# Last two fields' products on VectorE alone, and the last whole chunk of rows and the dense inputs summed later on TensorE

**Profile.** One profiled execution on the slowest core, in us unless ns is written; L12 is line 12 of the kernel. 1 busy time (PEld: TensorE's weight loads), 2 busy tenths in 40 slices (PEclk: granted clock), 3 DMA queues, 4 the chain that ended last, 5 costly groups with the idle time before them and its releaser, 6 DMA issues.

```text
span 563.9 us, 1667 instructions
## 1 busy us (share of the span) xinstructions
PE 140.9 (25%) x196; PEld 49.6 (9%) x196; DVE 419.7 (74%) x246; ACT 147.0 (26%) x349; POOL 401.2 (71%) x425
## 2 busy tenths in 40 slices
PE   0000000604354000424335000243254100071346
PEld 0000000201110000201111000111011000020111
DVE  3204299989984099998993179998993369998991
ACT  0000005213531023403451012503442011603442
POOL 6777777777777777777777777777777777777410
PEclk9999999956756555565666555575667555585676
DMA  6122322221122222221122232221112223122000
GB/s 152 13 14 13 13 13 14 13 13 14 14 12 13 13 13 13 14 13 13 14 13 14 13 14 13 13 14 13 14 13 14 13 12 14 14 13 13 3 0 1
DMA packets 18168, 8.97 MB, mean 16 GB/s; under 512 B 9568, under 2 KB 18157, under 8 KB 18157
## 3 DMA queue, kind: packets, MB, share of 16 engines
q0 software_dynamic: 13312, 6.84, 21.9%
q1 hardware_dynamic: 4846, 2.04, 1.6%
HBM read 8.85 MB, written 0.01 MB: 16 GB/s over the span
## 4 chain that ended last, share of the span: by engine, by line
POOL 63%; issue 26%; DVE 8%; PE 2%; DMA 1%; ACT 1%; DVEq 0%; POOLq 0%; ACTq 0%
POOL rows L243 63%; DVE pairs L305 4%; DVE prod L290 3%; PE ps_h L524 1%; PE ps_h L543 1%; DMA rows<-in_L_rec_tables,which 1%; DMA raw<-in_r_sparse_inputs 0%; ACT pair_rows L426 0%; DVE pair_rows L338 0%; ACT scores L460 0%; DVE pairs_T L325 0%; PE ps_end L550 0%; ACT hidden L454 0%; ACT hidden L447 0%; DVE rows_T L315 0%
## 5 line engine op out<-in xcount | busy, mean ns | idle before, releaser
L243 POOL DMA_INDIRECT rows<-in_L_rec_tables,which x416 | 393.2, 945 | 128.5 <-issue 126.5
L290 DVE TENSOR_TENSOR prod<-ps_copy,rows 128x128 f32<-128x128 f32 (+13 forms) x104 | 195.9, 1909 | 8.0 <-ACT ps_copy L392 8.0
L305 DVE TENSOR_REDUCE pairs<-prod 128x76 f32<-128x2432 f32 (+7 forms) x72 | 196.9, 2739 | 0.0
L509 PE MATMUL ps_h<-field_rows,wz 128*128 128x512 f32 x96 | 61.2, 803 | 293.1 <-ACT field_rows L403 293.1
L315 DVE STREAM_TRANSPOSE rows_T<-rows 128x512 f32<-128x512 f32 (+1 forms) x28 | 18.5, 662 | 113.8 <-DMA rows<-in_L_rec_tables,which 113.8
L392 ACT COPY ps_copy<-rows 128x128 f32<-128x128 f32 (+2 forms) x60 | 20.8, 346 | 256.6 <-DMA rows<-in_L_rec_tables,which 256.3
L524 PE MATMUL ps_h<-pair_rows,w_pair 96*128 96x512 f32 (+2 forms) x64 | 54.6, 1017 | 100.4 <-ACT pair_rows L426 79.9
L403 ACT COPY field_rows<-rows_T 32x512 f32<-32x512 f32 (+1 forms) x128 | 65.1, 509 | 44.7 <-DVE rows_T L315 43.0
L509 PEld LDWEIGHTS ps_h<-field_rows,wz 128*128 128x128 f32 x96 | 24.4, 264 | 332.7 <-issue 290.2
L426 ACT COPY pair_rows<-pairs_T 32x256 f32<-32x256 f32 (+1 forms) x96 | 33.5, 349 | 74.6 <-DVE pairs_T L325 73.5
L524 PEld LDWEIGHTS ps_h<-pair_rows,w_pair 96*128 96x128 f32 (+2 forms) x64 | 18.8, 315 | 132.9 <-ACT pair_rows L426 70.2
(11 more groups left out here) (23 smaller groups left out, 20.5 us busy)
## 6 DMA issues: line engine op xcount, KB each, us to landing
rows<-in_L_rec_tables,which POOLq DMA_INDIRECT x416, 3.4
wz<-in_L_rec_w_z SPq DMA_DIRECT2D x1, 768.0 KB, 5.8
w_pair<-in_w_low SPq DMA_DIRECT2D x1, 288.0 KB, 5.2
w_back<-in_w_high SPq DMA_DIRECT2D x1, 288.0 KB, 5.5
raw<-in_r_sparse_inputs SPq DMA_DIRECT2D x1, 156.0 KB, 2.3
w<-in_L_rec_W SPq DMA_DIRECT2D x1, 128.0 KB
dense_in<-in_r_dense_inputs SPq DMA_DIRECT2D x1, 104.0 KB, 3.6
w_pair<-in_L_rec_w_z SPq DMA_DIRECT2D x1, 64.0 KB, 5.5
```

Of the source, the lines that this page charges most:

```text
L243: nc.gpsimd.indirect_dma_start(rows[:, r % 2, f, k, :], None, table_rows, bass.IndirectOffsetOnAxis(ap=which[:, t, f:f + 1], axis=0),).the ...
L290: ins = nc.vector.tensor_tensor(products(n, s)[:, 0:tiles, at:at + g + 1, :], own.broadcast_to([P, tiles, g + 1, E]), rows[:, r % 2, 0:g + ...
L305: nc.vector.tensor_reduce(pairs[:, :, first:end], products(n, s), AX.X, ALU.add).then_inc(summed, 1)
L509: ins = nc.tensor.matmul(ps_h0[:, h, :], wz[:, j, h * P:(h + 1) * P], field_rows[:, j, :, :].rearrange("p t b -> p (t b)"), start=(j == 0) ...
```

**Timings so far.**

- time, median of 3 runs: 564.21 us (564.0 to 564.46)
- profiled execution: its own time / span: 565.71 / 563.9 us
- VectorE busy: 419.7 us (74%)
- GpSimd busy: 401.2 us (71%)
- TensorE matmul busy: 140.9 us (25%)
- ScalarE busy: 147.0 us (26%)
- mean granted clock of TensorE: 0.672
- last gather issued (timeline, start): 522.38 us
- last reduce of pairs done (timeline): 548.92 us

**Computes.**

```python
embed = tables[arange(26)[None, :], sparse_inputs]        # [2048, 26, 32]
p   = einsum('bfe,bge->bfg', embed, embed)                # symmetric in f, g
l_z = einsum('bfe,feh->bh', embed, w_z)                   # h: 256
l_p = einsum('bfg,fgh->bh', p, w_p)
l_1 = relu(concatenate([l_z + l_p + l_b, dense_inputs], -1))   # 256 + 13
h   = relu(l_1 @ W1 + b1)                                 # 128
out = sigmoid(h @ Wf + bf)
```

**Change tried.** VectorE makes all products, in all rounds; GpSimd only gathers. In every round TensorE sums chunk 5 of rows and the dense inputs after pair block 2 instead of before it (the dense inputs stood after chunk 3).

```diff
-    SHARED = NS - 2
-    HALF = K // 2
...
# in the GpSimd block, behind the gathers
-            r = ROUNDS - 1
-            for s in range(SHARED, NS):
-
-                n = NS * r + s
-                first, end = STAGES[s]
-                pool.wait_ge(landed[r][unit_of(end - 1)], DMA * K * (UNITS[unit_of(end - 1)][1] - UNITS[unit_of(end - 1)][0]))
-                pool.wait_ge(summed, n - PRODS + 1)
-                for g in range(first, end):
-                    at = pairs_before(g) - pairs_before(first)
-                    own = rows[:, r % 2, g, HALF:K, :].rearrange("p k (o e) -> p k o e", o=1)
-                    ins = nc.gpsimd.tensor_tensor(products(n, s)[:, HALF:K, at:at + g + 1, :],
-                                                  own.broadcast_to([P, K - HALF, g + 1, E]),
-                                                  rows[:, r % 2, 0:g + 1, HALF:K, :].rearrange("p f k e -> p k f e"), ALU.mult)
-                ins.then_inc(half_multiplied, 1)
...
# VectorE, multiply
-                tiles = HALF if r == ROUNDS - 1 and s >= SHARED else K
-                    own = ps_copy[:, (NU * r + u) % COPIES, g - UNITS[u][0], 0:tiles, :].rearrange("p k (o e) -> p k o e", o=1)
+                    own = ps_copy[:, (NU * r + u) % COPIES, g - UNITS[u][0], :, :].rearrange("p k (o e) -> p k o e", o=1)
-                    ins = nc.vector.tensor_tensor(products(n, s)[:, 0:tiles, at:at + g + 1, :],
-                                                  own.broadcast_to([P, tiles, g + 1, E]),
-                                                  rows[:, r % 2, 0:g + 1, 0:tiles, :].rearrange("p f k e -> p k f e"), ALU.mult)
+                    ins = nc.vector.tensor_tensor(products(n, s)[:, :, at:at + g + 1, :],
+                                                  own.broadcast_to([P, K, g + 1, E]),
+                                                  rows[:, r % 2, 0:g + 1, :, :].rearrange("p f k e -> p k f e"), ALU.mult)
...
# VectorE, add_up
-                if r == ROUNDS - 1 and s >= SHARED:
-                    dve.wait_ge(half_multiplied, s - SHARED + 1)
...
# TensorE, in every round
                 for j in range(*MOVES[0]):
                     sum_lz(r, j)
-                sum_dense(r)
                 for c in range(*PAIR_MOVES[0]):
                     sum_lp(r, c)
-                for j in range(*MOVES[1]):
+                first, end = MOVES[1]
+                for j in range(first, end - 1):
                     sum_lz(r, j)
                 for c in range(*PAIR_MOVES[1]):
                     sum_lp(r, c)
+
+                sum_lz(r, end - 1)
+                sum_dense(r)
                 sum_lp(r, TAIL)
```

More of the change, by code:

```diff
@@ L169, in pnn_kernel @@
         summed = sem("summed")
-        half_multiplied = sem("half_multiplied")
         rows_turned = sem("rows_turned")
@@ L189, in pnn_kernel @@
         FIELD_END = [next(g for g in range(NF) if pairs_before(g + 1) >= end) for end in PAIR_END]
-        def products(n, s):
-            first, end = STAGES[s]
-            return prod[:, n % PRODS, 0:K * stage_pairs(s) * E].rearrange("p (k n e) -> p k n e", k=K, e=E)
         block = ctx.enter_context(nc.Block())
@@ L276, in indices, with products @@
                                                op0=ALU.max, op1=ALU.add).then_inc(which_made, 1)
+            def products(n, s):
+                first, end = STAGES[s]
+                return prod[:, n % PRODS, 0:K * stage_pairs(s) * E].rearrange("p (k n e) -> p k n e", k=K, e=E)
             def multiply(r, s):
```

**Estimate beforehand.** Bound: VectorE's gapless last-round chain, then TensorE's last block, hidden layer 1 and logit; earlier rounds, GpSimd's gathers. 564.2 + 3.4 (products) - 3.5 (high clock) = 564.1 us; predicted 564.3 us, range 563.6 to 566.6.

**Effect.** Change in run time: +0.33%.

The changed kernel took 567.16 us (median of 42 executions, 565.26 to 570.33), the kernel before 565.42 us over as many. The ratio is 1.0033, 95% interval 1.0023 to 1.0044: about 1.9 us slower. One execution of the kernel before, at 578.97 us, stands far outside the others and is left out of the ratio. Over the 42 the times of before fall into two groups: 20 lie from 563.5 to 564.7, 21 from 565.4 to 567.1. The 564.21 us given ahead of the prediction were the median of three executions, all three of the faster group. The changed kernel has groups too: 15 from 565.3 to 566.2, 20 from 567.0 to 567.9, 7 from 568.4 to 570.3. These groups turn out to be the key.

What follows compares the result with a forecast made beforehand.

Steps and rivals of the forecast that it cites:

- The price on VectorE: Last round: full products for the last two fields, about 3.45 and 3.58 us, add 3.4 us before TensorE's last block.
- the give-back of 3.5 us: End of last round: last block and hidden layer 1, 3.75 us each at low clock, together return 3.5 us at high clock.
- The high clock: End of last round: lasts through TensorE's last block and, rather more likely than not, through hidden layer 1.
- The rise: Last round: TensorE, working from 545.3 to about 552.5, gets the high clock near 549 to 551 us.
- the wait before the last block: Last round: TensorE's idle time before its last block shrinks from 5.0 us to some 1.7 us.
- The prediction's way to slower: Clock falls around the short wait: hidden layer 1 slow, 565.8 us; last block also slow, 567.6 us; slower overall 0.40.
- The new order: Earlier rounds: TensorE's changed order costs nothing, because those rounds go at the pace of GpSimd's gathers.

**Why the prediction was wrong.**

The main cause of the outcome: VectorE's other halves of the last two fields' products lengthen the chain by 3.4 us in every execution, while the higher TensorE clock gives back only about 1.5 us on average. With TensorE kept busy by extra matmuls in the last round, which held the clock high at the end in the traces, the kernel before took 562.68 us and the changed one 566.08 us, 3.40 us apart. Without them the difference is 1.9 us (ratio 1.0033, interval 1.0023 to 1.0044).

- **The price on VectorE was right.** The prediction had 3.45 and 3.58 us for the two full products and 3.4 us added. They took 3.48 and 3.58 us where the halves had taken 1.81 and 1.85 us, and with TensorE's old order and only the products moved the kernel was 3.3 us slower (ratio 1.0059, interval 1.0037 to 1.0082).
- **The step that failed is the give-back of 3.5 us in the sum "564.2 + 3.4 - 3.5".** It was taken from rows in which the last block and hidden layer 1 were both slow, 3.75 us each. But those rows belong to an execution of 565.71 us, and 564.2 was the median of three others, all of the faster of the kernel's two groups of times. Nearly half of the 3.5 us was already in the 564.2: with the products alone moved and the old order kept, the trace has hidden layer 1 at 1.98 us behind a slow last block, the trace of before has the same in its third round, and 565.71 less those 1.77 us is 563.9. That this sets the faster group of before is worked out, not traced. The kernel before with extra matmuls supports it: its slower group is gone, and its 562.68 us are a further 1.8 us below the 564.51 us of before on the same chip. From 564.2 the sum should have been 564.2 + 3.4 - 1.8 = 565.8 us, from the profiled execution 565.71 + 3.4 - 3.5 = 565.6 us, and the fastest group lies at 565.3 to 566.2.
- **The high clock was also expected to last through the last block, and in many executions it probably did not.** The rise came about as expected, twice between 550 and 551 us and once just before 553 us where 549 to 551 was forecast, and the wait before the last block did shrink, from 5.0 us to 0.7, 1.4 and 2.15 us in three traces, around the 1.7 us forecast. But in the trace with 1.4 us the clock fell just as the block began, the block took 3.65 us instead of 1.96, and the time was 567.26 us, in the middle of the largest group; 27 of 42 executions lie above the fastest group. The prediction's way to slower had one step slow, hidden layer 1, at 565.8 us. In the trace it was the block instead, a step of the same size, but the price started from 564.2 as well: from the profiled execution it is 565.71 + 3.4 - 1.8 = 567.3 us. So the range, which ended at 566.6, left out the most frequent outcome.
- **The new order cost nothing in the earlier rounds, and its gift was real.** Alone, without the products, it made the kernel 2.2 us faster (562.77 us; ratio 0.9961, interval 0.9947 to 0.9974). There TensorE stands idle for only 0.25 us before the last block. That is as good as the kernel before with extra matmuls (562.68 us). In the whole change the products push the last block 3.4 us away and reopen that wait. The two edits timed alone add up to 1.1 us slower, the whole to 1.9; the intervals are too wide to call this gap shown.

The same as a balance, each term as a share of the time of before: keeping the clock up is worth 0.0036 to the kernel before, or 2.0 us; between the two kernels with extra matmuls lie 0.0058, or 3.3 us; the changed kernel stands 0.0011, or 0.6 us, over its own form with extra matmuls. 3.3 - 2.0 + 0.6 = 1.9 us. The terms add up because each is a difference of the same measured ratios, so this sorts the cost and proves nothing. The 0.6 us is the least certain term: its two ratios come from different sets of executions, and their intervals overlap.

The same program had its last block at 1.96 us in two executions and at 3.65 us in a third. The Trainium skill, "TensorE: Matmul & The Clock Gate", section "What's actually happening", says that the hardware judges TensorE's activity on a schedule of its own that does not start with the kernel, so that the same kernel has a different number of slow matmuls from run to run. The traces agree with what it says of runs; the schedule itself no run here shows.

**What to carry to other kernels.**

A profile is one execution: before subtracting its rows from a median, compare its own time with that median, and where they differ by about the length of one step, start the sum from the profiled execution. Treat a saving that hangs on TensorE's clock as a gift that comes in some executions and is partly there already; a cost in the chain is paid in all. To price a clock-bound saving, fill TensorE's idle time in both kernels with work that delays nothing and compare those; and when two edits travel together, time each alone, for here one was worth 2.2 us and the other cost 3.3. Have many executions of the kernel before, too: three of them all fell in its faster group, 1.2 us below the median of 42.

**What the runs showed of the hardware.**

The length of the wait alone does not tell whether the high clock survives it. It outlasted a wait of 2.15 us in one execution of the changed kernel and was lost around a wait of 1.40 us in another. It also fell in the kernel before between 545 and 546 us (granted clock 0.86 in the first half of that slice, 0.50 in the second), while TensorE was at work on pair block 2.

VectorE's 128x3072 product, from 527.86 us, took 3.32 us in the kernel before, while GpSimd multiplied beside it, and 3.32 us after, with GpSimd idle. GpSimd's timeline in the kernel before:

```profile
527.47 3.54 POOL L258 TENSOR_TENSOR prod<-rows 128x1600 f32<-128x1600 f32 x1 [4.15 <-DVE pairs L305]
534.45 3.67 POOL L258 TENSOR_TENSOR prod<-rows 128x1664 f32<-128x1664 f32 x1 [3.44 <-DVE pairs L305]
```

The Trainium skill, "SBUF — State Buffer", section "SBUF: two separate sides", tells of a pair of ports that VectorE and GpSimd take in turns when a VectorE operation has two inputs in SBUF and GpSimd reads SBUF. This product reads one of its inputs, ps_copy, from PSUM, so by that rule no conflict was due, and the trace agrees. GpSimd's two halves took 3.54 and 3.67 us, where VectorE's took 1.81 and 1.85 us, yet they cost the chain nothing: the second was done at 538.12 us, and VectorE began to sum the products of these two fields only at 541.93 us.
